# Pacing the gathers by their own send, and moving one-hot blocks from ScalarE to VectorE in a DLRM tower

### What is the reference?

```python
# ids (2048, 40) int32; tbl_f (1000 to 125000 rows, 32); W (780, 32, 32); dense_w (780, 16)
e = jnp.stack([tbl_0[ids[:, 0]], ..., tbl_39[ids[:, 39]]], axis=1)        # (B, 40, 32)
xi, xj = e[:, idx_i, :], e[:, idx_j, :]                                   # the 780 pairs i < j
t = jnp.einsum('bpe,pef->bpf', xi, W)
p = jnp.einsum('bpf,bpf->bp', t, xj)
h = p @ dense_w + dense_b
z = layernorm(h) * gamma + beta                                           # 16 wide, eps 0.001
h = jnp.concatenate([z, dense_ctx], axis=1)                               # 32 wide
h = jnp.maximum(h @ W_top1 + b_top1, 0.0)                                 # 512
h = jnp.maximum(h @ W_top2 + b_top2, 0.0)                                 # 256
y = h @ W_top3
```

### Which lines change?

The memset between two gathers goes; a gather waits instead on a semaphore that GpSimd raises when it has issued the one ahead. VectorE makes 7 of the 8 blocks of chunk 1, all ahead of its first product (before: 6, three of them behind the products of chunk 0), and blocks 0 to 3 of chunk 3 (before: 0, 2, 4). ScalarE is left with 20 blocks, and the places of its copies among them are set anew.

```diff
 DVE_BEFORE = {
     (0, 0): 0, (0, 1): 0, (0, 2): 0, (0, 3): 0, (0, 4): 0, (0, 5): 0,
-    (1, 0): 0, (1, 1): 0, (1, 2): 0, (1, 4): 2, (1, 5): 2, (1, 6): 2,
-    (3, 0): 4, (3, 2): 4, (3, 4): 4,
+    (1, 0): 0, (1, 1): 0, (1, 2): 0, (1, 3): 0, (1, 4): 0, (1, 5): 0, (1, 6): 0,
+    (3, 0): 4, (3, 1): 4, (3, 2): 4, (3, 3): 4,
     (5, 0): 12, (5, 4): 13,
     (7, 0): 23, (7, 3): 25, (7, 6): 27,
 }
...
-_COPY_AFTER = [2, 4, 6, 9, 12, 15, 18, 22, 22, 22]
+_COPY_AFTER = [2, 3, 7, 9, 13, 15, 18, 20, 20, 20]
 ACT_STEPS = [step for n in range(len(ACT_ONES) + 1)
              for step in [('copy', J) for J in range(CHUNKS) if _COPY_AFTER[J] == n] + [('ones', q) for q in ACT_ONES[n:n + 1]]]
...
                         if at:
-                            if at > 1:
-                                pool.wait_ge(s_pace, at - 1)
-                            nc.gpsimd.memset(pace[:, :], 1).then_inc(s_pace, 1)
+                            pool.wait_ge(s_sent, at)
                         pool.indirect_dma_start(
                             x_rows[:, n, t, E * c:E * c + E], None, dram[f"tbl_{ORDER[CF * J + c]}"],
-                            bass.IndirectOffsetOnAxis(ap=idx[:, at:at + 1], axis=0),
+                            bass.IndirectOffsetOnAxis(ap=idx[:, at:at + 1], axis=0), engine_sem=s_sent,
                         ).then_inc(s_x[J], 16)
```

More of the change, by code:

```diff
@@ L108 @@
             PIECES[_first + _k * _count // HOT_K[_J]].append(('pick', ONES.index((_J, _k))))
-PACE = 640
 WARM_START, WARM_STATS, WARM_NORM = 22, 4, 3
@@ L140, in dlrm_tower @@
         hot_ids = sb("hot_ids", [P, len(HOT_CHUNKS), CF * NB], U16)
-        pace = sb("pace", [P, PACE], U16)
         hot_tbl = sb("hot_tbl", [P, TBL_BLOCKS, E])
@@ L186, in dlrm_tower @@
         s_one = sem("s_one")
-        s_pace = sem("s_pace")
+        s_sent = sem("s_sent")
         s_picked = sem("s_picked")
```

### What did one profiled run look like?

How to read it: one execution, slowest core, us unless ns; L and a number is a source line. 1 busy time by engine, 2 the same in 40 slices (tenths; PEclk the granted TensorE clock), 3 DMA queues, 4 the chain that set the end, 5 groups by cost and what they waited for, 6 DMA issues and landing times.

```text
span 117.2 us, 3367 instructions; the slowest of 8 cores (113.8 to 117.2 us)
## 1 busy us (share of the span) xinstructions
PE 103.5 (88%) x1283; PEld 59.6 (51%) x1283; DVE 84.0 (72%) x95; ACT 56.6 (48%) x66; POOL 67.4 (58%) x83
## 2 busy tenths in 40 slices
PE   4919887769779888999999999999999999998693
PEld 4916442435444453445555555455654565546491
DVE  2499666299409889349999937998999599933411
ACT  4491195899969999379999910001000100021212
POOL 0198989889898988988998998980000000000000
PEclk9995899999999999999999999999999999999999
DMA  0999970297802988006960002810000000000000
GB/s 14 207 251 263 317 256 11 15 217 204 282 9 45 122 280 255 16 11 189 219 256 7 12 11 35 233 21 6 6 3 0 6 0 0 6 0 0 0 6 0
DMA packets 5537, 11.11 MB, mean 95 GB/s; under 512 B 1905, under 2 KB 2962, under 8 KB 5394
## 3 DMA queue, kind: packets, MB, share of 16 engines
q1 hardware_dynamic: 4098, 10.21, 32.5%
q0 software_dynamic: 1280, 0.66, 3.9%
q10 hardware_dynamic: 144, 0.03, 0.1%
HBM read 10.89 MB, written 0.00 MB: 93 GB/s over the span
## 4 chain that ended last, share of the span: by engine, by line
PE 67%; ACT 11%; issue 10%; DMA 6%; DVE 4%; SPq 0%; ACTq 0%; DVEq 0%
PE t_ps L463 26%; PE h_ps L477 20%; PE plain_ps L431 13%; ACT hot_ones L324 8%; DMA hot_tbl<-hot_tables_dram 6%; DVE hot_ones L367 2%; PE t_ps L547 2%; ACT hot_ones L328 1%; PE t_ps L515 1%; ACT x_cols L315 1%; PE plain_ps L443 1%; PE t_ps L508 1%; PE plain_ps L547 1%; PE h_ps L547 1%; PE t_ps L533 1%
## 5 line engine op out<-in xcount | busy, mean ns | idle before, releaser
L383 DVE TENSOR_TENSOR prod<-t_ps,x_cols 128x1024 f32<-128x1024 f32 (+3 forms) x60 | 61.8, 1084 | 18.8 <-PE t_ps L463 17.5
L291 POOL DMA_INDIRECT x_rows<-tbl_dram,idx x40 | 41.1, 1028 | 11.1 <-POOL pace L290 6.3
L463 PE MATMUL t_ps<-x_cols,w 32*128 32x256 f32 x420 | 40.3, 405 | 1.7 <-ACT x_cols L315 1.3
L463 PEld LDWEIGHTS t_ps<-x_cols,w 32*128 32x128 f32 x420 | 24.8, 183 | 16.6 <-issue 16.1
L431 PE MATMUL plain_ps<-hot_ones,hot_tbl 128*32 128x256 f32 x336 | 24.6, 405 | 7.0 <-DMA hot_tbl<-hot_tables_dram 2.5
L477 PE MATMUL h_ps<-prod,dw 128*16 128x256 f32 x420 | 29.3, 382 | 0.0
L328 ACT ACTIVATE hot_ones<-hot_ones,one 128x1024 f32<-128x1024 f32 x22 | 25.3, 1151 | 2.0
L290 POOL MEMSET pace<- 128x640 uint16 x39 | 26.2, 673 | 0.0
L324 ACT ACTIVATE hot_ones<-hot_ids,idx 128x1024 f32<-128x1024 uint16 x22 | 25.0, 1139 | 1.6 <-DMA idx<-ids_in_dram 1.6
L367 DVE TENSOR_SCALAR hot_ones<-hot_ids,idx 128x1024 f32<-128x1024 uint16 x20 | 19.4, 1015 | 2.8 <-DMA idx<-ids_in_dram 2.8
L431 PEld LDWEIGHTS plain_ps<-hot_ones,hot_tbl 128*32 128x32 f32 x336 | 12.4, 115 | 16.8 <-issue 12.3
(11 more groups left out here) (43 smaller groups left out, 23.3 us busy)
## 6 DMA issues: line engine op xcount, KB each, us to landing
hot_tbl<-hot_tables_dram SPq DMA_DIRECT2D x4, 512.0 KB, 7.1
hot_ids<-hot_ids_dram SPq DMA_DIRECT2D x5, 256.0 KB, 5.3
w<-w_dram SPq DMA_DIRECT2D x1, 1216.0 KB, 8.0
w<-w_dram SPq DMA_DIRECT2D x1, 832.0 KB, 11.0
x_rows<-tbl_dram,idx POOLq DMA_INDIRECT x40
hot_tbl<-hot_tables_dram SPq DMA_DIRECT2D x1, 640.0 KB, 6.9
dw<-dw_dram SPq DMA_DIRECT2D x1, 592.0 KB, 9.8
w<-w_dram SPq DMA_DIRECT2D x1, 576.0 KB
```

Source lines behind the costliest of these rows:

```text
L291: pool.indirect_dma_start(x_rows[:, n, t, E * c:E * c + E], None, dram[f"tbl_{ORDER[CF * J + c]}"], bass.IndirectOffsetOnAxis(ap=idx[:, at ...
L383: nc.vector.tensor_tensor(prod[:, o % PROD_RING, 0:n, :], slots_of(o), xj, ALU.mult).then_inc(s_prod, 1)
L463: last = nc.tensor.matmul(t_ps[:, o % T_RING, r % 2, slot, :], w[rows, W_BLOCK0[J] + I, :], x_cols[rows, I, :], start=True, stop=True, til ...
```

### How fast was the old version?

| | |
|---|---|
| median of 3 runs | 130.35 us (118.85, 130.35, 156.72) |
| the profiled execution | 118.79 us |
| its span, slowest core (core 3) | 117.2 us; the cores 113.8 to 117.2 us |
| TensorE matmul busy | 103.5 us (88%) |
| VectorE busy | 84.0 us (72%) |
| ScalarE busy | 56.6 us (48%) |
| GpSimd busy | 67.4 us (58%) |
| L367, VectorE's one-hot blocks | 20 instructions, mean 1015 ns |
| L324 and L328, ScalarE's one-hot blocks | 22 of each, mean 1139 and 1151 ns |
| L291 gathers; L290 the memset between two | 40, mean 1028 ns; 39, mean 673 ns |

### What was expected?

The prediction took ScalarE's fixed order of steps to bind up to about 41 us, and filled TensorE behind that. It summed 118.8 + 3.5 - 0.6 = 121.7 us and predicted 121.8 us, range 119.0 to 124.8 us.

### Faster or slower?

The edit cost 5.3% of the run time.

The changed kernel takes 125.67 us (median of 10 runs, 123.78 to 133.59) against 118.89 us before; the ratio is 1.053 (95% interval 1.046 to 1.059). It is 5.3% slower. The ratio, here and in the experiments, compares only the undisturbed executions of both kernels, so it is not the quotient of the two medians. The profiled execution took 123.19 us, with a span of 121.6 us on its slowest core (core 1), against 118.79 and 117.2 us (core 3) before. It is the quickest execution of the changed kernel, and the traces show 4.4 us of the loss on the slowest core.

A forecast was written before the change was run, and what follows sets the result against it.

The forecast's parts named there:

- ScalarE's order decides: Up to about 41 us ScalarE's fixed order binds; the order of the copies decides, each block ahead costing 2.28 us.
- Quicker gathers buy nothing by themselves: Over the whole kernel: nothing waits for a gather, so quicker gathers alone gain no time.
- Copy 1 at 20.1 us at best: ScalarE's copy of chunk 1: 20.80 us less the 0.72 us that picks waited for VectorE's blocks.
- From copy 2 to copy 3 5.5 us: Picks of chunk 3, their inputs ready: 5.5 us in place of 8.1 us, so copy 3 at 35.0 us against 33.77.
- 0.5 to 0.8 us given back behind copy 4: Chunk 5's blocks are all ready by then, so some 0.5 to 0.8 us of gaps come back.
- a possible extra of up to 1 us: TensorE after the longer gap at 25 to 30 us: a lower clock could add up to 1 us.
- the step up to copy 4: Copy 4 behind four more blocks after copy 3: 44.4 us against 40.90, 3.5 us late.
- The delay reaches the end: Behind chunk 5's blocks TensorE stays filled, so copy 4's delay of 3.5 us, less gaps given back, reaches the end.

### Why the direction was right and the size wrong

**The main cause.** The kernel became 5.3% slower (ratio 1.053, 1.046 to 1.059) because ScalarE's copies of finished chunks were put behind more of its one-hot blocks: copy 2 behind four blocks (before: two), copy 4 behind four after copy 3 (before: three). On the slowest core TensorE stood still for 5.2 and 3.3 us waiting for them, and behind those gaps it ran at about half its clock (granted 0.54 and 0.50). With only the copies put back to the distances of before, and everything else of the change kept, the kernel took 117.4 us against 118.3 us for the kernel before; with only the blocks and copies changed, and the memset kept, it was slower still (ratio 1.077). The late copies themselves are about half of the loss, the lower clock behind them the other half.

**ScalarE's order decides: right.** The forecast said that the copies' places, not the work moved or the gathers, set the time. The spacing it used, four blocks of 2.28 us and 0.3 us between copies, is what the trace shows: copy 1 at 18.77 and copy 2 at 28.18 us, 9.4 us apart, and copy 3 to copy 4 9.5 us.

**Quicker gathers buy nothing by themselves: right in the result, but its reason did not last.** With the pacing alone changed the kernel took 0.993 of the time before (0.987 to 0.999), and that with VectorE's quicker blocks in it. A gather waits 0.77 us in place of the memset's 0.65 us and its wait of 0.17 us. The reason given was that nothing waits for a gather. That was so on the core profiled before, while on six others TensorE waited 0.4 to 1.1 us for the rows of chunk 2; once copy 1 came earlier, it waited 2.5 to 2.8 us on seven of the eight cores. This did not make copy 2 late, which came straight from ScalarE's blocks.

**Copy 1 at 20.1 us at best: wrong, too late.** It came at 18.8 us on the slowest core and at 16.8 us in the median of the cores. The forecast took off only the 0.72 us that TensorE had waited for VectorE in chunk 1, and held that the picks otherwise take TensorE's own time. They did not: VectorE's blocks had set their pace. Thirteen blocks now took VectorE 8.9 to 9.1 us where nine had taken 9.0 us. So the picks of chunk 0 ended sooner (the median copy 0 at 11.8 us in place of 13.3 us), and no pick of chunk 1 waited for one of VectorE's blocks any more: on the slowest core its picks took 3.66 us, where they had taken 5.19 us from first to last. Copy 2 came 1.6 us later than before in the median of the cores (26.2 against 24.6 us), where the forecast had it 3.8 us later (29.5 against 25.66 us). This error alone would have made the forecast too slow, and it hid part of the next.

**From copy 2 to copy 3 5.5 us, and 0.5 to 0.8 us given back behind copy 4: wrong, and the step that failed.** The first stretch took 7.6 us on the slowest core and 8.1 us in the median of the cores, as long as before. From copy 4 to copy 5 the median was 9.7 us where it had been 8.5 us: nothing was given back, 1.1 us more was lost. The forecast counted these stretches with matmuls at full clock, and kept the lower clock as a possible extra of up to 1 us. It was no extra: 32 picks behind copy 2 took 3.48 us in place of 1.93 us, and 24 behind copy 4 took 2.79 us in place of 1.50 us, at a granted clock of 0.54 and 0.50. With the gaps filled by spare matmuls the clock stayed at 1.00, the same picks took 1.93 and 1.50 us, and the ratio fell from 1.053 to 1.026. So the clock cost about 2.7% of the time, some 3 us; both stretches were 1.3 us shorter in the median with the gaps filled. Even at full clock copy 2 to copy 3 took 6.8 us in the median, so 5.5 us was short by another 1.3 us. That the kernel with the gaps filled took 122.2 us, close to the forecast of 121.8 us, is therefore partly luck: copy 1 forecast too late and this stretch forecast too short took part of each other away. For the same reason the step up to copy 4 looks better than it was, 3.5 us late by the forecast and 4.0 us in the median; the miss shows at copy 5, 2.9 us late by the forecast and 5.1 us measured.

This agrees with the Trainium skill, TensorE: Matmul & The Clock Gate, section "What's actually happening": a gate lets through all or half of the clock pulses, by how busy the array has lately been. The trace shows both of its levels, 0.50 (1.2 GHz) behind the gaps and 1.00 (2.4 GHz) elsewhere.

**The delay reaches the end: right.** Between copy 5 and the last copy the median core took 40.7 us after and 40.8 us before; TensorE is filled there. The 5.1 us of copy 5 are the 5.1 us of the last copy.

**Open.** The traces have 4.4 us of the loss on the slowest core and 5.1 us on the median one; 5.3% is 6.2 to 6.3 us, so some 1 to 2 us of it have no trace. In other executions one or two cores stood 2 to 3 us above the rest (a span of 123.2 us where the median was about 121.5 us). A further gap on single cores, such as the one seen behind copy 5 when copy 4 alone was moved, could do that, but there is no trace of those executions, so it is not shown. Why the clock fell behind that gap on two cores and not on others with the same gap is open too. Nor do the two runs that moved one copy each add up to shares: moving copy 2 alone (122.29 us) put four blocks ahead of the next copy, and moving copy 4 alone (123.75 us) put five.

### What carries over to other kernels?

When an engine works by a fixed list that mixes production for later stages with a short step that others wait for now, count the producing steps ahead of each short step: once the engine has no idle time, each is a delay in full, and taking production off it does not help if the short steps are put further back in the list. Price a gap on TensorE by what runs behind it at the lower clock as well as by the delay itself; here the one cost about as much as the other. And when a faster helper engine lets a stage begin early, check which fixed place in a list loses the time again: copy 1 came 2.9 us earlier here, and copy 2 1.6 us later.

### What did the runs show of the hardware?

- GpSimd's memset slowed VectorE's one-hot blocks: 1015 and 1035 ns with it, 755 and 764 ns without, in two kernels each. This agrees with the Trainium skill, GPSIMD Engine Reference, section "1. Specifications": GpSimd's SBUF interfaces are shared with VectorE, with "contention with DVE instructions in a 2-port perf mode or with two SBUF inputs". No trace names the mode in which a block runs. VectorE's products, which read one input from PSUM, were not slowed: 1084 ns in the mean with the memset, 1086 ns without.
- A gather that waits for the one ahead to be issued begins 0.77 us after that one ends, one every 1.71 us; with the memset of 0.65 us it was every 1.76 us (stretches in which the gathers took 0.94 and 0.95 us).
- TensorE's clock was still at 0.91 in a stretch of 2.5 us without matmuls (core 0 of the changed kernel, 18.5 to 21.0 us) and at 0.50 in the 5.6 us behind it, although TensorE worked for 3.66 us of them; it did not come back before 30 us. So the 32 picks behind copy 2 took 3.64 us there, after a gap of 1.99 us, as they took 3.48 us on core 1 after one of 5.20 us. The two stretches on core 0:

```profile
18.50:21.00 2.50, 0.00 (x0) 0.00 (x0) 2.50 (x3) 2.41 (x3) 1.71 (x2) 0.91 0.07 11
21.00:26.60 5.60, 3.66 (x24) 1.65 (x24) 2.18 (x4) 5.41 (x7) 3.29 (x4) 0.50 0.75 167
```
